# A weighted sum and three graph attention layers: 8 of every 49 columns of rows picked by one-hot products on TensorE

## The chip, the core and the metric

The kernel runs on one core of a Trainium2 chip. The metric is the device time of one execution in microseconds (us). The core has TensorE (PE in the profile, its weight loads as PEld), VectorE (DVE), ScalarE (ACT), GpSimd (POOL) and SyncE (SP). Data lies in DRAM, in SBUF (128 partitions) or in PSUM (8 banks, written by TensorE and read by VectorE and ScalarE). DMA moves data between DRAM and SBUF.

## The reference

Four graph networks run in turn over 6250 nodes of 64 features and 200000 edges sorted by destination: a logsumexp network of three layers, a weighted sum, an attention layer and a graph attention network (GAT) of three layers. The change touches the second and the last. In short:

```
# weighted sum
h   = relu(layer_norm(x))
agg = segment_sum(edge_weight[:, None] * h[src], dst)      # then + h, two linear layers, batch norms
# graph attention, three times
h  = x @ W
e  = leaky_relu((h @ a_src)[src] + (h @ a_dst)[dst], 0.2)
ex = exp(e - segment_max(e, dst)[dst])
out = segment_sum(ex[:, None] * h[src], dst) / segment_sum(ex, dst)   # with a self loop per node
```

What both need is `h[src]`: one row of 64 numbers for each of 200000 edges.

## The kernel before

The edges are cut into 128 chunks of 1568, one to a partition, and each chunk into 32 blocks of T = 49 columns. In a column stands one edge of each partition. The loops over blocks are `for i in 16 pairs, for b in 0, 1`; all tiles with a `b` are double buffers. The stages run one behind the other, with a barrier of all engines between them.

In a block of the weighted sum (`edges_weighted_sum`) or of a graph attention layer (`edges_graph`):

- GpSimd waits until the sums of the block two before are done (`done[b]`), runs the tiny `hold` and then 49 indirect DMAs (`gathers`, L568). Each fetches 128 rows of the node table, one per partition, by the indices in one column of `index`, into `got[b]`.
- VectorE waits for all 49 (`filled[b]`), copies the indices of the block after next (`next_index`, L563), multiplies the rows by their weights (L979; in graph attention L1477, behind the short chain L1467 to L1475 and three exponentials on ScalarE, L1488 to L1490), and runs 64 scans over the 49 columns, one per feature (L983, L1480). A scan adds along the chunk and starts anew where the destination changes. It then signals `done[b]`.
- SyncE stores the block's running sums (`record64`, `record66`). A later stage, `collect`, gathers from them each node's last sum.

TensorE does nothing in these block loops. The rows of the table are laid out by node `128 j + p`, with j from 0 to 48. Before the block loop of a graph attention layer GpSimd also runs 49 scatters (L1415) into `by_first`. In the sources the order of each engine is written by hand, and semaphores tie the engines; nothing reorders it.

## Time and profile before

| | us |
|---|---|
| median of 3 runs | 19930.67 (19922.66 to 19933.18) |
| the profiled execution | 19947.43 |
| its span in the trace | 19945.7 |
| GpSimd busy | 13995.7 (70%) |
| VectorE busy | 10415.5 (52%) |
| TensorE busy | 7281.3 (37%) |
| ScalarE busy | 2119.0 (11%) |

The page's picture in 40 slices of 499 us shows the stages. The logsumexp layers fill slices 1 to 13, the weighted sum the next four, the attention layer slices 19 to 26 (there TensorE is busy and its granted clock is high), and the three graph attention layers the last 14:

```profile
PE   4555344444555200037988889840000100010000
DVE  5777566655666422226888888852333333333333
POOL 5777477766777477745777777727777677767776
PEclk6555555555555555557999999965555555555555
```

Busy shares are averages over stages with different limits, so each stage is read by itself. A group's mean duration in the lists is that of one instruction from its start to its end; instructions of one engine overlap, so a row of them is timed best from a merged line of the timeline.

### The profile page before, as it was taken

Reading aid. Unit: us, or ns where it says so; the run is one execution under the profiler, and the core shown is the slowest. Engines: PE = TensorE matmul, PEld = TensorE weight load, DVE = VectorE, ACT = ScalarE, POOL = GpSimd, SP = SyncE. Lnnn points to the kernel's source line nnn. Section 1 sums busy time; section 2 is a strip of 40 time slices with the busy share of each in tenths; the row PEclk is TensorE's granted clock in tenths of the full one; section 3 lists DMA queues with packets and bytes.
Section 4 is the critical chain, followed back from the end, with each engine's and each line's share of the span. In section 5 each row is a group of like instructions: output and inputs, shape, how many; then the busy total and the mean of one; then the engine's idle time right before and its main releaser. Section 6 shows DMA issues by size and latency. Waiting matters only on the chain. (4 is left out here: it accounts for less than half of the span.)

```text
span 19945.7 us, 154886 instructions
## 1 busy us (share of the span) xinstructions
PE 7281.3 (37%) x39425; PEld 5013.1 (25%) x39425; DVE 10415.5 (52%) x33054; ACT 2119.0 (11%) x3589; POOL 13995.7 (70%) x14897
## 2 busy tenths in 40 slices
PE   4555344444555200037988889840000100010000
PEld 2333222222222100025777777740000100010000
DVE  5777566655666422226888888852333333333333
ACT  1222222232222100000000000000000000000000
POOL 5777477766777477745777777727777677767776
PEclk6555555555555555557999999965555555555555
DMA  3333233333333211117999999932222222222222
GB/s 92 119 119 118 85 120 120 120 114 94 128 122 122 65 52 52 52 40 175 242 241 242 235 245 239 243 80 50 54 54 54 47 54 54 54 46 54 54 54 57
DMA packets 789626, 2172.83 MB, mean 109 GB/s; under 512 B 340826, under 2 KB 352700, under 8 KB 736876
## 3 DMA queue, kind: packets, MB, share of 16 engines
q1 hardware_dynamic: 179772, 955.73, 14.4%
q0 software_dynamic: 468928, 539.55, 13.0%
q10 hardware_dynamic: 140336, 670.41, 12.7%
q8 instruction: 281, 4.60, 0.1%
q14 instruction: 309, 2.53, 0.0%
HBM read 1298.79 MB, written 865.81 MB: 109 GB/s over the span
## 5 line engine op out<-in xcount | busy, mean ns | idle before, releaser
L568 POOL DMA_INDIRECT got<-table,index x6272 | 5982.1, 954 | 1892.6 <-issue 1890.7
L568 POOL DMA_INDIRECT got<-table_a,index x4704 | 4449.9, 946 | 1419.0 <-issue 1419.0
L563 DVE COPY index<-src_i 128x49 int32 x224 | 49.5, 221 | 7288.6 <-DMA got<-table_a,index 3991.8
L1156 PE MATMUL banks<-c_w,zt 64*128 64x256 f32 x28224 | 3351.7, 390 | 102.8 <-DVE logit L1214 55.0
L1156 PEld LDWEIGHTS banks<-c_w,zt 64*128 64x128 f32 x28224 | 2739.6, 192 | 521.9 <-DVE logit L1214 102.9
L485 PE MATMUL banks<-ident,tail_m 128*64 128x128 f32 (+1 forms) x4 | 1.6, 407 | 6258.8 <-PEq L1538 6200.5
L568 POOL DMA_INDIRECT xg<-table,index x1568 | 1482.2, 945 | 781.8 <-issue 477.6
L641 PE MATMUL banks<-ea,w 64*128 64x256 f32 (+1 forms) x1600 | 945.8, 692 | 2890.2 <-ACT hid L757 2843.0
L568 POOL DMA_INDIRECT qg<-table_q,index x1568 | 1486.9, 948 | 477.9 <-issue 469.7
L662 PE MATMUL banks<-w,hid 128*128 128x256 f32 x3136 | 1632.6, 675 | 0.0
L485 PEld LDWEIGHTS banks<-ident,tail_m 128*64 128x64 f32 (+1 forms) x4 | 0.6, 142 | 6259.7 <-issue 6259.7
L1480 DVE TENSOR_TENSOR_SCAN rec<-banks,rec,got 128x49 f32<-128x49 f32 x6144 | 1306.5, 297 | 3.4
L684 DVE TENSOR_TENSOR_SCAN rec<-banks,rec,got 128x49 f32<-128x49 f32 x6144 | 1305.0, 314 | 0.0
L696 DVE TENSOR_TENSOR_SCAN rec<-banks,rec,got 128x49 f32<-128x49 f32 x5664 | 1203.8, 309 | 186.2 <-ACT got L778 186.2
L641 PEld LDWEIGHTS banks<-ea,w 64*128 64x128 f32 x1600 | 393.6, 305 | 3398.3 <-ACT hid L757 2971.2
L1208 DVE TENSOR_TENSOR zt<-hc,banks 128x1152 f32<-128x1152 f32 x784 | 1063.1, 1357 | 288.4 <-PE banks L1144 149.7
L662 PEld LDWEIGHTS banks<-w,hid 128*128 128x128 f32 x3136 | 918.7, 324 | 479.2 <-issue 341.6
L1249 DVE TENSOR_TENSOR_SCAN rec<-banks,rec 128x56 f32<-128x56 f32 x3712 | 882.9, 332 | 0.0
L487 PE MATMUL banks<-ident,rec 128*64 128x128 f32 x7 | 2.9, 416 | 2064.9 <-PEq L953 2064.9
L476 POOL DMA_INDIRECT collected<-record,last_i x392 | 389.2, 993 | 495.7 <-SPq L465 293.2
L1488 ACT ACTIVATE banks<-banks 128x49 f32<-128x49 f32 x96 | 18.8, 196 | 6065.3 <-DVE banks L1475 6065.3
L764 ACT ACTIVATE net_out<-banks 128x512 f32<-128x512 f32 (+1 forms) x800 | 471.0, 589 | 1489.7 <-PE banks L662 1489.7
(320 smaller groups left out, 9809.9 us busy)
## 6 DMA issues: line engine op xcount, KB each, us to landing
hc<-in_edge ACTq DMA_DIRECT2D x1576, 288.0 KB
record<-rec SPq DMA_DIRECT2D x96, 3136.0 KB, 14.4
wg<-edge_net SPq DMA_DIRECT2D x392, 512.0 KB
record<-rec SPq DMA_DIRECT2D x96, 1617.0 KB, 5.6
edge_net<-net_out ACTq DMA_DIRECT2D x64, 2048.0 KB
record<-rec SPq DMA_DIRECT2D x29, 4032.0 KB, 16.3
got<-table,index POOLq DMA_INDIRECT x6272, 2.4
got<-table_a,index POOLq DMA_INDIRECT x4704, 2.4
```

The costliest lines, as they stand in the source:

```text
L476: nc.gpsimd.indirect_dma_start(collected[:, j, :], None, record, bass.IndirectOffsetOnAxis(ap=at_last[:, j:j + 1], axis=0)).then_inc(recor ...
L563: v.tensor_copy(index, src_i[:, bass.ds((i * 2 + b + 2) * T, T)])
L568: nc.gpsimd.indirect_dma_start(where[:, t, :], None, source, bass.IndirectOffsetOnAxis(ap=index[:, t:t + 1], axis=0)).then_inc(filled, 16)
L641: nc.tensor.matmul(hid_bank[:, 0:w * P], w1[:, :], ea[:, c:c + w, :].rearrange("k c e -> k (c e)"), start=True, stop=True).then_inc(net_hi ...
L662: last = nc.tensor.matmul(out_bank[:, k * 2 * O:(k + 1) * 2 * O], hid[g % 2][:, k * P:(k + 1) * P], w2[:, :], start=False, stop=k == w - 1)
L684: last = v.tensor_tensor_scan(now[:, :, f], flags, got[b][:, :, f], past[:, T - 1, f:f + 1], ALU.add, ALU.max)
L696: last = v.tensor_tensor_scan(now[:, :, D + f], fall[:, :, k], got[b][:, :, f], past[:, T - 1, D + f:D + f + 1], ALU.mult, ALU.add)
L764: s.activation(net_out[:, c:c + w, :].rearrange("p c o -> p (c o)"), out_bank[:, 0:w * 2 * O], ACT.Copy).then_inc(net_out_ready.sem, 1)
L1156: last = nc.tensor.matmul(product[p % 2][:, c, :], zt[p % 2][c * D:(c + 1) * D, k, :], c_w[c * D:(c + 1) * D, k, :], start=k == 0, stop=k ...
L1208: v.tensor_tensor(zt[p % 2][:, :, :], sh[p % AHEAD], along(xt[p % 2], S), ALU.mult).then_inc(z_ready.sem, 1)
L1249: last = v.tensor_tensor_scan(now[:, :, o], fall[:, :, o // DH], now[:, :, o], past[:, T2 - 1, o:o + 1], ALU.mult, ALU.add)
L1480: last = v.tensor_tensor_scan(now[:, :, f], fall[:, :], got[b][:, :, f], past[:, T - 1, f:f + 1], ALU.mult, ALU.add)
```

## The change

In the weighted sum and in the three graph attention layers GpSimd gathers only 41 (`BY_POOL`) of a block's 49 columns. The rows of the other 8 (`BY_PE`) come from the node table in SBUF by products on TensorE, in two groups g of 4 columns (512 edges):

- `split` writes the table once per layer as three bfloat16 parts whose sum is the float32 value.
- A node number is coded in two: its lane with its upper part (`code_lane`), and which of 8 node tiles it is (`code_half`). The codes are worked out on VectorE ahead of the weighted sum's loop, stored in DRAM, and loaded by SyncE block by block (`load`). `spread_codes` brings the lane codes to all partitions of banks 4 and 6, by 8 float32 products.
- `one_hots` (VectorE, 7 instructions for a group) compares them with each partition's number: 512 columns of bfloat16 one-hots for each of 7 uppers.
- `pick` (TensorE) sums parts times one-hots: 25 pairs of node tiles times 3 parts are 75 products of 512 columns, into banks 0 to 3.
- `flags` (VectorE, 4 instructions for a group) multiplies each bank by whether the column's node is in it. Those of group 0 stand among the scans, at scan 26 (12 in graph attention), those of group 1 behind the last scan.
- `to_rows` (TensorE, 16 float32 products for a group) turns and folds this into rows in bank 5, and `land` (ScalarE) copies them into `got` of the next block.

So TensorE picks the 8 columns of block n+1 while VectorE works on block n; the first block's 8 columns are gathered before the loop. In graph attention the source logits of the 8 columns are worked out on VectorE (`scored`, a product and a sum of 8 x 64).

```
+BY_PE, BY_POOL, HALF = 8, T - 8, 4
+UPPERS, PAIRED = -(-NT // 8), 4
+ROWS = P * 14
...
+        class ColumnsByPE:
...
+                self.parts = sb(st, "parts", [P, 3, NT + 1, D], BF16)
+                self.hot = [sb(st, f"hot{g}", [P, UPPERS, HALF * P], BF16) for g in range(2)]
+                self.kept_half = [sb(st, f"kept_half{g}", [P, PAIRED, HALF * P]) for g in range(2)]
+                self.lane = [sb(st, f"lane{k}", [BY_PE, P]) for k in range(2)]
+                self.half = [sb(st, f"half{k}", [P, BY_PE * P]) for k in range(2)]
+                self.code, self.rows = [bank[4], bank[6]], bank[5][:, 0:HALF * D]
...
+            def load(self, sp, first_row, n):
+                k = n % 2
+                sp.dma_start(self.lane[k][:, :], code_lane[bass.ds(first_row, BY_PE), :]).then_inc(self.codes_here[k].sem, 16)
+                sp.dma_start(self.half[k][:, :], code_half[0:1, bass.ds(first_row * P, BY_PE * P)].to_broadcast([P, BY_PE * P])).then_inc(self.codes_here[k].sem, 16)
...
+            def split(self, v, table_rows, rest, part, sig):
+                v.memset(self.parts[:, :, NT, :], 0.0)
+                step(v, v.tensor_copy(self.parts[:, 0, 0:NT, :], table_rows), sig, 1)
+                step(v, v.tensor_tensor(rest, table_rows, self.parts[:, 0, 0:NT, :], ALU.subtract), sig, 2)
+                step(v, v.tensor_copy(self.parts[:, 1, 0:NT, :], rest), sig, 3)
+                v.tensor_tensor(self.parts[:, 2, 0:NT, :], rest, self.parts[:, 1, 0:NT, :], ALU.subtract).then_inc(part.sem, 1)
+            def spread_codes(self, pe, times, k):
+                pe.wait_ge(self.codes_here[k].sem, times)
+                for g in range(2):
+                    for t in range(HALF):
+                        at = g * HALF + t
+                        last = nc.tensor.matmul(self.code[g][:, t * P:(t + 1) * P], ident[0:BY_PE, at:at + 1].to_broadcast([BY_PE, P]),
+                                                self.lane[k][:, :], start=True, stop=True)
+                    last.then_inc(self.spread.sem, 1)
...
+                with pe.Fori(0, PAIRS) as i:
+                    for b in range(2):
+                        for g in range(2):
+                            self.pick(pe, i, b, g)
+                        self.spread_codes(pe, i * 32 + 32 * (b + 1), b)
+                        for g in range(2):
+                            self.to_rows(pe, i, b, g)
+            def pick(self, pe, i, b, g):
+                for u in range(UPPERS):
+                    pe.wait_ge(self.hot_ready.sem, i * (4 * UPPERS) + ((2 * b + g) * UPPERS + u + 1))
+                    pairs = [w for w in range(PAIRED) if 8 * u + 2 * w < NT]
+                    for k in range(3):
+                        for w in pairs:
+                            if u == 0 and k == 0 and g == 1:
+                                pe.wait_ge(self.flagged.sem, i * 16 + (8 * b + self.turn(w) + 1))
+                            j = 8 * u + 2 * w
+                            stop = k == 2 and j + 8 >= NT
+                            last = nc.tensor.matmul(bank[w][:, :], self.parts[:, k, j:j + 2, :].rearrange("p j f -> p (j f)"), self.hot[g][:, u, :],
+                                                    start=u == 0 and k == 0, stop=stop)
+                            if stop:
+                                last.then_inc(self.picked.sem, 1)
...
+            def turn(self, w):
+                return (w - 1) % PAIRED
+            def to_rows(self, pe, i, b, g):
+                pe.wait_ge(self.flagged.sem, i * 16 + (8 * b + 4 * g + 4))
+                pe.wait_ge(self.landed.sem, i * 4 + (2 * b + g + 2))
+                for t in range(HALF):
+                    for w in range(PAIRED):
+                        last = nc.tensor.matmul(self.rows[:, t * D:(t + 1) * D], self.kept_half[g][:, w, t * P:(t + 1) * P], fold[:, :],
+                                                start=w == 0, stop=w == PAIRED - 1)
+                last.then_inc(self.folded.sem, 1)
+            def one_hots(self, v, i, b, g):
+                v.wait_ge(self.spread.sem, i * 4 + (2 * b + g + 1))
+                for u in range(UPPERS):
+                    v.tensor_scalar(self.hot[g][:, u, :], self.code[g], lanes[:, u:u + 1], None, ALU.is_equal).then_inc(self.hot_ready.sem, 1)
+            def flags(self, v, i, b, g):
+                v.wait_ge(self.folded.sem, i * 4 + (2 * b + g + 1))
+                for n in range(PAIRED):
+                    w = (n + 1) % PAIRED
+                    v.wait_ge(self.picked.sem, i * 16 + (8 * b + 4 * g + n + 1))
+                    v.scalar_tensor_tensor(self.kept_half[g][:, w, :], self.half[1 - b][:, g * HALF * P:(g + 1) * HALF * P], halves[:, w:w + 1],
+                                           bank[w][:, :], ALU.is_equal, ALU.mult).then_inc(self.flagged.sem, 1)
+            def land(self, s, i, b, g, got, done):
+                s.wait_ge(self.folded.sem, i * 4 + (2 * b + g + 3))
+                if g == 0:
+                    s.wait_ge(done.sem, i + (b + 1))
+                at = BY_POOL + g * HALF
+                s.activation(got[:, at:at + HALF, 0:D], self.rows.rearrange("p (t f) -> p t f", f=D), ACT.Copy).then_inc(self.landed.sem, 1)
...
+                        g.iota(lanes_i[:, 0, :], pattern=[[P, UPPERS]], base=0, channel_multiplier=1).then_inc(numbered.sem, 1)
+                        gathers(g, index[:, 0, BY_POOL:T], got[0][:, BY_POOL:T, :], filled[0].sem, table)
                         with g.Fori(0, PAIRS) as i:
                             for b in range(2):
                                 g.wait_ge(pool.sem, pool.base + 2 * i + b)
                                 g.wait_ge(done[b].sem, i + 1)
                                 hold(g).then_inc(pool.sem, 1)
-                                gathers(g, index[:, b, :], got[b], filled[b].sem, table)
+                                gathers(g, index[:, b, 0:BY_POOL], got[b][:, 0:BY_POOL, :], filled[b].sem, table)
...
                         with v.Fori(0, PAIRS) as i:
                             for b in range(2):
+                                by_pe.one_hots(v, i, b, 0)
+                                by_pe.one_hots(v, i, b, 1)
                                 v.wait_ge(done[1 - b].sem, i + b + 1)
...
-                                v.wait_ge(filled[b].sem, 16 * T * (i + 1))
+                                v.wait_ge(filled[b].sem, i * (16 * BY_POOL) + (16 * (BY_POOL if b else T)))
+                                v.wait_ge(by_pe.landed.sem, i * 4 + (2 * b + 2))
                                 next_index(v, index[:, b, :], i, b)
                                 v.tensor_tensor(got[b][:, :, :], got[b][:, :, :], over(weight_t, D), ALU.mult).then_inc(vec.sem, 1)
                                 v.wait_ge(vec.sem, vec.base + 4 * i + 2 * b + 2)
                                 v.wait_ge(kept[b].sem, 16 * i + 16)
                                 for f in range(D):
+                                    if f == 26:
+                                        by_pe.flags(v, i, b, 0)
                                     last = v.tensor_tensor_scan(rec[b][:, :, f], cont_t, got[b][:, :, f], rec[1 - b][:, T - 1, f:f + 1], ALU.mult, ALU.add)
                                 last.then_inc(done[b].sem, 1)
+                                by_pe.flags(v, i, b, 1)
...
+                                sp.wait_ge(by_pe.flagged.sem, i * 16 + (8 * b + 8))
+                                by_pe.load(sp, i * (2 * T) + ((b + 3) * T + BY_POOL), b + 3)
...
+                        by_pe.split(v, hw, agg, parted, parting)
...
+                                link(1, v.tensor_tensor(scored[:, :, :], got[b][:, BY_POOL:T, 0:D], along(a_src, BY_PE), ALU.mult))
+                                link(2, v.tensor_reduce(got[b][:, BY_POOL:T, D], scored[:, :, :], X, ALU.add))
+                                link(3, v.tensor_tensor(raw[:, :], got[b][:, :, D], ade[:, bass.ds((i * 2 + b) * T, T)], ALU.add))
...
+                                    if f == 12:
+                                        by_pe.flags(v, i, b, 0)
...
```

GpSimd in the weighted sum, one turn of the loop (`got0_4` and `got1_4` are the two buffers of rows). Before:

```order
L960 REGISTER_ALU [waits pool_done]
L558 TENSOR_TENSOR holder_1<-holder_1 128x1 [waits sum_record_ready0]
L568 DMA got0_4<-table,index_4 128x64 x49
L958 REGISTER_ALU
L558 TENSOR_TENSOR holder_1<-holder_1 128x1 [waits sum_record_ready1,pool_done]
L568 DMA got1_4<-table,index_4 128x64 x49
```

Now:

```order
L1090 REGISTER_ALU [waits pool_done]
L566 TENSOR_TENSOR holder_1<-holder_1 128x1 [waits sum_record_ready0]
L685 DMA got0_4<-table,index_4 128x64 x41
L1088 REGISTER_ALU
L566 TENSOR_TENSOR holder_1<-holder_1 128x1 [waits sum_record_ready1,pool_done]
L685 DMA got1_4<-table,index_4 128x64 x41
```

Eight indirect DMAs fewer stand in each block, behind the same waits.

TensorE in the weighted sum, from the end of the first group's products of a block to the first product of the next block (before, TensorE has no row here). Now:

```order
L645 MATMUL banks<-hot0_1,parts_1 128x512 [waits sum_hot_ready]
L645 MATMUL banks<-hot0_1,parts_1 128x512 x2
...
L645 MATMUL banks<-hot1_1,parts_1 128x512 [waits sum_flagged]
...
L621 MATMUL banks<-lane0_1,ident_1 128x128 [waits sum_codes_here0]
L621 MATMUL banks<-lane0_1,ident_1 128x128 x7
L655 ISA [waits sum_flagged]
L658 MATMUL banks<-fold_1,kept_half0_1 128x64 [waits sum_landed]
...
L658 MATMUL banks<-fold_1,kept_half1_1 128x64 [waits sum_landed]
L658 MATMUL banks<-fold_1,kept_half1_1 128x64 x15
L637 REGISTER_ALU
L645 MATMUL banks<-hot0_1,parts_1 128x512 [waits sum_hot_ready]
```

The second group waits for the flags of the first (its banks are the same), and the next block's picks stand behind the folding of this one.

VectorE in the weighted sum, at a block's rows. Before:

```order
L563 COPY index_4<-src_i_1 128x49
L979 TENSOR_TENSOR got0_4<-got0_4,banks 128x3136
L980 REGISTER_ALU
L981 ISA [waits vec_done]
L983 SCALAR_TENSOR_TENSOR rec0_4<-banks,rec1_4,got0_4 128x49 [waits sum_record_stored0]
L983 SCALAR_TENSOR_TENSOR rec0_4<-banks,rec1_4,got0_4 128x49 x63
```

Now:

```order
L571 ISA [waits sum_landed,sum_rows_here0]
L571 COPY index_4<-src_i_1 128x49
L1142 TENSOR_TENSOR got0_4<-got0_4,banks 128x3136
...
L1148 SCALAR_TENSOR_TENSOR rec0_4<-banks,rec1_4,got0_4 128x49 x25
L671 REGISTER_ALU [waits sum_folded]
L672 SCALAR_TENSOR_TENSOR kept_half0_1<-half1_1,halves_1,banks 128x512 [waits sum_picked]
...
L1148 SCALAR_TENSOR_TENSOR rec0_4<-banks,rec1_4,got0_4 128x49 x38
L671 REGISTER_ALU [waits sum_folded]
L672 SCALAR_TENSOR_TENSOR kept_half1_1<-half1_1,halves_1,banks 128x512 [waits sum_picked]
```

Behind the landed rows, the first group's flags now stand inside the scans, and the second group's between the last scan and the next block's one-hots.

## Rows read from the trace of the kernel before

**Rows 1.** Costliest groups of the page: busy us, mean ns, idle before and releaser.

```profile
L568 POOL DMA_INDIRECT got<-table,index x6272 | 5982.1, 954 | 1892.6 <-issue 1890.7
L568 POOL DMA_INDIRECT got<-table_a,index x4704 | 4449.9, 946 | 1419.0 <-issue 1419.0
L563 DVE COPY index<-src_i 128x49 int32 x224 | 49.5, 221 | 7288.6 <-DMA got<-table_a,index 3991.8
```

**Rows 2.** Timeline, one block of the weighted sum: start us, us, what, idle before.

```profile
7139.95 0.20 POOL L558 TENSOR_TENSOR holder<-holder 128x1 f32<-128x1 f32 x1
...
7142.05 0.19 DVE L563 COPY index<-src_i 128x49 int32 x1 [44.08 <-DMA got<-table,index]
7142.15 3.41 DVE L979 TENSOR_TENSOR got<-got,banks 128x3136 f32<-128x3136 f32 x1
...
7145.60 13.61 DVE L983 TENSOR_TENSOR_SCAN rec<-banks,rec,got 128x49 f32<-128x49 f32 x64
...
7201.20 0.21 POOL L558 TENSOR_TENSOR holder<-holder 128x1 f32<-128x1 f32 x1
```

**Rows 3.** Timeline, one block of the first graph attention layer.

```profile
13802.00 0.23 DVE L563 COPY index<-src_i 128x49 int32 x1 [41.14 <-DMA got<-table_a,index]
...
13808.20 13.61 DVE L1480 TENSOR_TENSOR_SCAN rec<-banks,rec,got 128x49 f32<-128x49 f32 x64
```

**Rows 4.** Timeline, matmuls: 49 bfloat16 products of 128 columns; 49 float32 products of 64.

```profile
1107.96 5.42 PE L650 MATMUL banks<-hot_lo,hot_hi 128*49 128x128 bf16 x49 [2.02 <-DVE hot_lo L712]
...
8767.52 21.14 PE L499 MATMUL banks<-chain,select 128*128 128x64 f32 x98 [8.86 <-DMA select<-selection]
```

**Rows 5.** Windows: stretch, its us, busy of PE, PEld, DVE, ACT, POOL (instructions), PEclk, DMA, GB/s.

```profile
1110.40:1113.80 3.40, 3.40 (x31) 3.10 (x28) 0.00 (x0) 0.00 (x0) 2.49 (x4) 0.54 0.94 400
1113.80:1117.20 3.40, 0.29 (x2) 0.00 (x0) 0.00 (x0) 0.00 (x0) 2.77 (x4) 0.96 1.03 431
8768.00:8788.00 20.00, 20.00 (x95) 20.00 (x95) 5.63 (x9) 10.42 (x47) 15.43 (x16) 0.50 0.12 26
2240.00:2246.00 6.00, 6.00 (x57) 6.00 (x55) 0.15 (x1) 5.95 (x28) 4.70 (x5) 1.00 0.20 57
13237.00:13247.80 10.80, 10.11 (x92) 9.91 (x90) 3.53 (x9) 4.08 (x8) 0.00 (x0) 0.97 0.00 0
13251.20:13258.00 6.80, 6.80 (x31) 5.40 (x29) 1.03 (x3) 1.77 (x3) 0.00 (x0) 0.51 0.00 0
9124.00:13049.00 3925.00, 3510.00 (x28864) 2833.83 (x28866) 3239.53 (x8314) 59.21 (x98) 2968.22 (x3135) 0.95 0.98 239
```

**Rows 6.** Groups by shape, VectorE and ScalarE reading PSUM: busy us, mean ns, idle.

```profile
L764 ACT ACTIVATE net_out<-banks 128x256 f32<-128x256 f32 x32 | 12.3, 383 | 54.4 <-PE banks L662 54.4
...
L290 DVE TENSOR_SCALAR select<-banks,chan_f 128x512 f32<-128x512 f32 x12 | 9.0, 751 | 11.6 <-PE banks L307 11.6
...
L439 DVE COPY q_nodes<-banks 128x512 f32<-128x512 f32 x12 | 8.3, 692 | 28.9 <-PE banks L417 28.9
```

**Rows 7.** Timeline, GpSimd beside VectorE with both inputs in SBUF.

```profile
13498.72 3.42 DVE L1453 TENSOR_TENSOR_SCAN ade<-cont,firsts 128x1568 f32<-128x1568 f32 x1
13498.95 3.96 POOL L568 DMA_INDIRECT got<-table_a,index  x1 [0.31 <-issue]
```

**Rows 8.** Timeline, the end of the weighted sum's block loop.

```profile
8731.48 0.94 POOL L568 DMA_INDIRECT got<-table,index  x1 [0.30 <-issue]
8734.11 0.19 DVE L563 COPY index<-src_i 128x49 int32 x1 [43.51 <-DMA got<-table,index]
...
8757.04 0.13 PEld L487 LDWEIGHTS banks<-ident,rec 128*64 128x64 f32 x1 [2064.97 <-issue]
```

More of the change, by code:

```diff
@@ L961, in _ @@
                                 hold(g).then_inc(pool.sem, 1)
-                                gathers(g, index[:, b, :], got[b], filled[b].sem, table)
+                                gathers(g, index[:, b, 0:BY_POOL], got[b][:, 0:BY_POOL, :], filled[b].sem, table)
+                    @block.tensor
+                    def _(pe):
+                        by_pe.prime(pe, None)
+                        pe.wait_ge(constants.sem, 2)
+                        pe.wait_ge(parted.sem, 1)
+                        by_pe.program(pe)
+                    @block.scalar
+                    def _(s):
+                        by_pe.prime(None, s)
+                        with s.Fori(0, PAIRS) as i:
+                            for b in range(2):
+                                for g in range(2):
+                                    by_pe.land(s, i, b, g, got[1 - b], done[1 - b])
                     @block.vector
@@ L1476, in _ @@
+                                link(7, v.tensor_tensor(fall[:, :], fall[:, :], neg_t[:, :], ALU.add))
                                 v.wait_ge(act.sem, act.base + 2 * i + b + 1)
[L1477 to L1478 removed]
+                                link(8, v.tensor_tensor(got[b][:, :, 0:D], got[b][:, :, 0:D], over(p_wide, D), ALU.mult))
@@ L1490, in _ @@
                                 s.activation(p[:, :], p[:, :], ACT.Exp).then_inc(act.sem, 1)
+                                for g in range(2):
+                                    by_pe.land(s, i, b, g, got[1 - b], done[1 - b])
                     @block.sync
@@ L1498, in _ @@
                         start_count(sp, kept)
+                        for n in (1, 2):
+                            by_pe.load(sp, n * T + BY_POOL, n)
                         with sp.Fori(0, PAIRS) as i:
```

99 lines of the change are left out of this document (87 added, 12 removed).

## The prediction

> **What bounds the kernel now.** The page's list of costliest groups comes first: the gathers hold GpSimd for 0.95 us each with 0.30 us of issue behind each, and VectorE waits 7289 us in all for rows to land [rows 1]. Then the timeline of one block [rows 2]. GpSimd comes to its `hold` every 61.25 us, which is 49 gathers of 1.250 us with nothing between. VectorE starts when the rows are there, multiplies, scans for 13.61 us and is done 17.2 us after its start; it then idles about 44 us. Graph attention is the same with a longer start: 6.2 us from the rows to the first scan [rows 3]. So in these four layers (4 x 32 blocks, some 7840 us of the span) the number of gathers sets the time. TensorE idles there.
>
> **What the change takes away.** A layer issues 8 + 32 x 41 = 1320 gathers in place of 1568, so 248 fewer, 992 in four layers. At 1.250 us each that is -1240 us, and a block lasts 41 x 1.250 = 51.3 us. This holds only while everything else fits in 51.3 us.
>
> **What it adds on VectorE.** A block gets 14 one-hot instructions and 8 flag instructions of 512 elements from PSUM. Alone such an instruction lasts 0.69 to 0.75 us [rows 6]; in a row they start closer, as the scans do (0.213 us apart [rows 2]). I take 0.62 us, between 0.53 and 0.75: 22 x 0.62 = 13.6 us. With some 18 us of old work that is 32 us in the weighted sum, and with 1.4 us for `scored` and its sum 35 us in graph attention. It fits into the 44 us of idle time, less the 10 that a block loses. The one-hots stand ahead of the wait for rows, so they lie in that wait.
>
> **What it adds on TensorE.** This is the part that no row shows as such, and it has two prices, since the granted clock has two levels. A bfloat16 product of 128 columns takes 5.42 / 49 = 0.11 us at 0.54 of full speed [rows 4, 5]; so 512 columns take four times 0.107, 0.43 us at 1.2 GHz and 0.215 at 2.4. A float32 product of 64 columns stands as two records, 21.14 us for 98 [rows 4], so 0.43 us at 1.2 GHz, and 2 x 6.00 / 57 = 0.21 at 2.4 [rows 5]. A block then costs: picks 2 x 75 products, 32.2 us fast or 64 slow; spreading 8 products, 1.7 or 3.5; folding 32 products, 6.7 or 13.8. With about 1.5 us for the two handovers (a flag instruction of 0.62 us, a `land` of 0.38 [rows 6]) the round is **42 us fast and 83 us slow**. The bound is 51.3.
>
> Which clock? A dense burst of 49 bfloat16 products ran at the low level, and right behind it the granted clock was 0.96 [rows 5]. In the attention stage, with PE busy 3510 of 3925 us, it was 0.95 [rows 5]. So 16 us of unbroken 512-column products should get the high level after their first few us. Against that stand the float32 products of 64 columns: 20 us of them, PE busy without a gap, stayed at 0.50, and in another stage the clock fell from 0.97 to 0.51 though PE was busy all through [rows 5]. The folding is such work. I expect the clock to fall during it and the next block's picks to start low. A start at the low level costs some 5.4 us at half speed (the burst's length [rows 4]), a loss of 2.7 us, and the folding perhaps 3 more: 42 + 2.7 + 3 = 48 us. If TensorE also idles between the groups, the second group starts low too: 50.5 us. Both are under 51.3, by little. I take it that the gathers still set the pace.
>
> The order within the block allows it. Count from the landing of the rows. Group 0's flags begin at 3.55 + 26 x 0.213 = 9.1 us in the weighted sum [rows 2], at 6.2 + 1.4 + 12 x 0.213 = 10.2 in graph attention [rows 3], and end 2.5 us later. Picks of group 1 run from about 12.5 to 29 or 31, spreading and folding to 40 or 42, the next group 0 to 58 or 61. It is wanted at 51.3 + 9.1 = 60.4. If it is late by some us VectorE waits, but `done` then comes at about 25 us instead of 21, where GpSimd wants it at 51.3: there is room. Queued behind VectorE's new waits in its scans are only the rest of the scans and `done`; behind TensorE's wait for flags only its own work; behind SyncE's wait for the flags the load of codes, wanted a block later. On ScalarE `land` stands behind the exponentials and is ready for the next ones.
>
> **Side costs.** First, a VectorE instruction with two SBUF inputs holds up GpSimd: a gather beside a scan of 3.42 us lasted 3.96 instead of 0.94 us [rows 7], so 0.88 of the instruction's length. `scored` is such a one, about 0.62 us, once per block in 96 blocks. It costs 0 to 0.55 us each; I take 0.4, +38 us. The two subtractions of `split` (3136 elements, twice the elements of that scan's 1568; as that scan and the 3.41 us product [rows 2, 7] show, about 3.4 us each) cost 2 x 3.0 us per layer, the casts and the code arithmetic 0 to 10. I take 37 us in four layers, between 0 and 65.
>
> The Trainium skill, "SBUF — State Buffer", section "Who interferes with whom", says that a VectorE instruction with two SBUF inputs contends with GpSimd instructions that read SBUF, and infers that descriptor generation is not stalled by it. By that rule these terms would be 0 and the time 75 us lower. The trace speaks against the inference: the gather of 3.96 us.
>
> The product from PSUM does not hold GpSimd up: through the 3.41 us of L979 the gathers go on at their pace, 49 in 61.25 us [rows 2]. One-hots and flags read PSUM, so I charge nothing for them.
>
> Second, the end of each layer. The last block's picks have no gathers to hide behind. Before, 22.9 us pass from the last rows to the next stage [rows 8]; now the flags of group 0 (11.6), picks (16 to 19), spreading, folding and landing must end, 38 to 50 us. I take 43, so +20 us, in four layers **+80** (60 to 110). At a layer's start stand 10 code instructions of 896 elements (under 1 us each, by the 3.41 us of 3136 [rows 2]), the 4 of `split` (3.4 each), 14 one-hots and two short DMA trips, some 45 us in all, beside the first block's 61 us of gathers: nothing on the path.
>
> **The sum.** -1240 + 38 + 37 + 80 = -1085 us. From the profiled execution, 19947, that is 18862; it lay 17 us above the median, so **18845** for the median. With the bounds of these terms the case spans 18770 to 18960.
>
> **The rivals.**
>
> *TensorE sets the pace, at mixed clock.* Both groups start low (2 x 2.7), folding (13.8) and spreading (3.5) run low altogether: 32.2 + 5.4 + 13.8 + 3.5 + 1.5 = 56.4 us. That is 5.1 us over the gathers in 31 x 4 blocks, +630: 19475. A round of 53 us gives +210, 19055. For it speaks the clock that stayed at 0.50 through dense 64-column products [rows 5]; against it that a round without idle time keeps the second group warm. Chance 0.16.
>
> *The clock stays low (the other side).* If the picks run at 1.2 GHz, a round takes 83 us against 61.25 before: (83 - 61.25) x 31 x 4 = +2700, and 22,700 with the ends. It decides at a round of 61.25 us, which is a bit over half of all TensorE work at the low level. Against it: the rise behind the 49 products. Chance 0.07.
>
> The Trainium skill, "TensorE: Matmul & The Clock Gate", section "HAM oscillation — how this bites in real kernels", describes a kernel whose bursts of matmuls stand between waits and each run at the low clock. Taken whole, that rule makes our groups, which also stand between waits, run low throughout: this rival, 22,700. A burst of 5.42 us did start low, but its end found the clock risen [rows 4, 5]; no row here shows such a loop.
>
> *VectorE's new instructions hold up the gathers.* The flags read one SBUF tensor, one SBUF scalar and PSUM. If they held GpSimd as two SBUF inputs do, 8 x 0.62 x 0.88 = 4.4 us a block, +540: 19390. If the one-hots did too, 12 us a block, more than the 10 saved: about 20,300. Rows 2 speak against both. Chance 0.05.
>
> **Chances.** Forecast 0.70 (18770 to 18960), mixed clock 0.16, low clock 0.07, held gathers 0.05 (a third of it slower), 0.02 for others. Below 18770 I see little. To leave out no more than 2 in 10 the range goes into the mixed case, to 19250. About 0.2% is what a measurement of this kernel can tell. Faster 0.90, same 0.01, slower 0.09.
>
> **What would show it.** Right: `hold` every 51.3 us in all four layers; GpSimd with 992 gathers fewer, of 0.94 us; VectorE's longest wait still for gathered rows; granted clock near 1.0 in the picks and lower around the folding; the span from the last rows to the next stage some 20 us longer. Wrong: `hold` waiting for `done`, VectorE waiting at its flags for PE with the gathers long landed (mixed or low clock), gathers lasting 1.2 us or more beside flags.

## The result, and the profile after

| | before | after |
|---|---|---|
| median of 4 runs, us | 19931.92 (19922.66 to 19951.08) | **18805.72** (18790.3 to 18816.01) |
| profiled execution, us | 19947 | 18814.93 |
| its span, us | 19945.7 | 18813.2 |

The ratio is 0.9433, with a 95% interval of 0.9417 to 0.945. The forecast was 18845, so it was 39 us too high.

The costliest groups of the page answer to [rows 1]; the last three are the new work on TensorE and VectorE (columns: count, then busy us and mean ns, then idle before and its releaser):

```profile
L685 POOL DMA_INDIRECT got<-table,index x6024 | 5759.5, 956 | 1816.6 <-issue 1816.1
L645 PE MATMUL banks<-hot,parts 128*128 128x512 bf16 x19200 | 4502.8, 399 | 507.0 <-DVE kept_half L672 507.0
L685 POOL DMA_INDIRECT got<-table_a,index x3960 | 3746.7, 946 | 1192.1 <-issue 1191.3
...
L571 DVE COPY index<-src_i 128x49 int32 x224 | 49.0, 219 | 3179.7 <-DMA got<-table,index 2229.2
...
L658 PE MATMUL banks<-fold,kept_half 128*128 128x64 f32 x8192 | 1429.1, 356 | 70.7 <-ACT got L680 70.7
...
L672 DVE SCALAR_TENSOR_TENSOR kept_half<-half,halves,banks 128x512 f32<-128x512 f32 x1024 | 696.0, 743 | 900.6 <-PE banks L645 881.8
...
L665 DVE TENSOR_SCALAR hot<-banks,lanes 128x512 bf16<-128x512 f32 x1792 | 1191.0, 744 | 17.2 <-PE banks L621 17.2
```

There are 248 + 744 = 992 gathers fewer, each as long as before, with the same 0.30 us behind it. VectorE's wait for rows fell from 7289 to 3180 us, and a new wait stands beside it: 882 us for TensorE's picks.

The timeline of one weighted sum block answers to [rows 2] (start us, us, engine, line, what; the gathers and the weight loads are left out):

```profile
7508.68 0.20 POOL L566 TENSOR_TENSOR holder<-holder 128x1 f32<-128x1 f32 x1
7510.29 0.22 DVE L571 COPY index<-src_i 128x49 int32 x1 [8.85 <-DMA got<-table,index]
7510.43 3.41 DVE L1142 TENSOR_TENSOR got<-got,banks 128x3136 f32<-128x3136 f32 x1
7513.87 5.58 DVE L1148 TENSOR_TENSOR_SCAN rec<-banks,rec,got 128x49 f32<-128x49 f32 x26
7521.70 2.72 DVE L672 SCALAR_TENSOR_TENSOR kept_half<-half,halves,banks 128x512 f32<-128x512 f32 x4 [2.25 <-PE banks L645]
...
7524.48 16.36 PE L645 MATMUL banks<-hot,parts 128*128 128x512 bf16 x75 [1.74 <-DVE kept_half L672]
...
7539.80 2.72 DVE L672 SCALAR_TENSOR_TENSOR kept_half<-half,halves,banks 128x512 f32<-128x512 f32 x4 [7.34 <-PE banks L645]
7540.77 2.04 PE L621 MATMUL banks<-lane,ident 8*128 8x128 f32 x16
7542.44 9.30 DVE L665 TENSOR_SCALAR hot<-banks,lanes 128x512 bf16<-128x512 f32 x14
...
7559.93 0.20 POOL L566 TENSOR_TENSOR holder<-holder 128x1 f32<-128x1 f32 x1
```

`hold` comes every 51.25 us here. Over the 31 periods of a graph attention layer the mean is 51.26 us, and none is longer than 51.30. So GpSimd never waits for `done`, and the gathers set the pace. VectorE still waits for rows last (8.85 us). It also waits 2.25 and 7.34 us for TensorE's picks at its two groups of flags, and that moves nothing in the period.

Windows over one graph attention block show the granted clock (columns as in [rows 5]):

```profile
14200.00:14216.90 16.90, 12.42 (x58) 5.44 (x56) 11.98 (x29) 0.48 (x3) 13.08 (x15) 0.94 0.18 28
14217.00:14221.40 4.40, 4.40 (x11) 1.60 (x12) 4.40 (x22) 0.00 (x0) 3.18 (x5) 0.50 0.14 23
14221.60:14235.40 13.80, 13.80 (x65) 6.22 (x63) 7.08 (x32) 0.00 (x0) 10.45 (x12) 1.00 0.45 148
14237.60:14243.40 5.80, 5.80 (x33) 5.76 (x32) 5.80 (x10) 0.00 (x0) 4.56 (x5) 0.60 0.43 120
14244.20:14251.00 6.80, 6.80 (x33) 6.80 (x34) 2.44 (x5) 0.00 (x0) 5.15 (x6) 0.50 0.17 28
14251.20:14255.80 4.60, 4.60 (x12) 1.63 (x11) 0.67 (x2) 0.38 (x1) 3.82 (x5) 0.50 0.16 29
14256.00:14269.00 13.00, 13.00 (x62) 5.93 (x61) 8.79 (x23) 0.48 (x3) 9.70 (x11) 1.00 0.15 26
```

In this block both groups of picks start at 1.2 GHz, with 11 products at 0.43 us each, and go on at 2.4 GHz; in the folding the clock falls to 1.2 GHz. Not every block is like it. Of the 128 blocks, group 0 starts low in 119, for 4 to 11 products. Group 1 starts low in 53 and runs all of its 75 products at the high level in the other 75, as at 7524.48 above, where they take 16.36 us. What stood before it tells the two kinds apart: TensorE had idled 1.74 us in each of the 75 blocks, and 2.3 us or more in each of the 53. The mean granted clock in the loops of all four layers is 0.86 to 0.87.

**Where the time went**, by the first and the last gather of each layer, in us:

| | before | after | difference |
|---|---|---|---|
| weighted sum | 1958.7 | 1656.2 | -302.5 |
| graph attention, three layers | 1962.6, 1961.8, 1961.9 | 1652.3, 1652.1, 1652.2 | -929.7 |
| last gather to the next stage's first | 26.2, 29.4, 29.5, 29.5 | 50.0, 48.2, 51.8, 50.4 | +85.8 |
| the 49 scatters ahead of each attention layer | 61.3, 61.8, 61.8 | 67.6, 68.0, 67.0 | +17.7 |
| everything else | | | -3.8 |
| span | 19945.7 | 18813.2 | -1132.5 |

A graph attention layer gave 310 us, the weighted sum 7.6 less: its first block lasted 58.1 us, since its `split` runs beside gathers. In the other layers `split` runs beside the scatters. The times of this table are those of the two profiled executions.

### The profile page after: what moved, and what is told of

Its sections match the earlier page's. It is cut to its first block and busy times, and to the rows that moved or that the text cites. A ratio compares the mean times of both kernels' runs of the same rounds, so it can differ in the third digit from the quotient of the medians.

```text
span 18813.2 us, 221894 instructions
## 1 busy us (share of the span) xinstructions
PE 13439.9 (71%) x68945; PEld 8580.3 (46%) x68945; DVE 12474.5 (66%) x36096; ACT 2220.2 (12%) x3853; POOL 13088.0 (70%) x13910
## 3 DMA queue, kind: packets, MB, share of 16 engines
q0 software_dynamic: 437184, 506.22, 13.6%
## 5 line engine op out<-in xcount | busy, mean ns | idle before, releaser
L685 POOL DMA_INDIRECT got<-table,index x6024 | 5759.5, 956 | 1816.6 <-issue 1816.1
L645 PE MATMUL banks<-hot,parts 128*128 128x512 bf16 x19200 | 4502.8, 399 | 507.0 <-DVE kept_half L672 507.0
L685 POOL DMA_INDIRECT got<-table_a,index x3960 | 3746.7, 946 | 1192.1 <-issue 1191.3
L645 PEld LDWEIGHTS banks<-hot,parts 128*128 128x128 bf16 x19200 | 1970.2, 103 | 3002.4 <-DVE kept_half L672 569.9
L658 PE MATMUL banks<-fold,kept_half 128*128 128x64 f32 x8192 | 1429.1, 356 | 70.7 <-ACT got L680 70.7
L658 PEld LDWEIGHTS banks<-fold,kept_half 128*128 128x128 f32 x8192 | 1384.0, 267 | 107.7 <-ACT got L680 92.2
L672 DVE SCALAR_TENSOR_TENSOR kept_half<-half,halves,banks 128x512 f32<-128x512 f32 x1024 | 696.0, 743 | 900.6 <-PE banks L645 881.8
L665 DVE TENSOR_SCALAR hot<-banks,lanes 128x512 bf16<-128x512 f32 x1792 | 1191.0, 744 | 17.2 <-PE banks L621 17.2
```

What stands on the lines that cost most here:

```text
L645: last = nc.tensor.matmul(bank[w][:, :], self.parts[:, k, j:j + 2, :].rearrange("p j f -> p (j f)"), self.hot[g][:, u, :], start=u == 0 an ...
L658: last = nc.tensor.matmul(self.rows[:, t * D:(t + 1) * D], self.kept_half[g][:, w, t * P:(t + 1) * P], fold[:, :], start=w == 0, stop=w == ...
L665: v.tensor_scalar(self.hot[g][:, u, :], self.code[g], lanes[:, u:u + 1], None, ALU.is_equal).then_inc(self.hot_ready.sem, 1)
L685: nc.gpsimd.indirect_dma_start(where[:, t, :], None, source, bass.IndirectOffsetOnAxis(ap=index[:, t:t + 1], axis=0)).then_inc(filled, 16)
```

## The experiments

Seven kernels with one edit each, one with a larger size of the same edit, and two that put two edits together. Periods are those from `hold` to `hold`.

### The weighted sum alone

`edges_graph` is that of before; all else is the changed kernel.

```
-                                gathers(g, index[:, b, 0:BY_POOL], got[b][:, 0:BY_POOL, :], filled[b].sem, table_a)
+                                gathers(g, index[:, b, :], got[b], filled[b].sem, table_a)
```

> The new columns stand in the weighted sum alone; the three graph attention layers are those of before. If the layers add up by themselves, this one brings what it brought in the full change: 302.5 us less from its first to its last gather, 23.8 us more behind its last gather, so about 279 us less than before, 19653. In a period of 51.3 us from hold to hold in the weighted sum and 61.35 us in graph attention. If the four layers shared something (a cost that the change pays once, or a clock that one layer leaves to the next), it comes out more than 20 us away from that.

Measured: 19659.0 us (19649.83 to 19662.54), ratio 0.9862, 0.9846 to 0.9879. The weighted sum took 1656.2 us from first to last gather and 46.4 behind it, the attention layers 1962.7, 1962.1 and 1962.1. The layers add up by themselves.

### Two parts instead of three

```
-                    for k in range(3):
+                    for k in range(2):
```

> The third bfloat16 part of each row is left out (100 products of 512 columns a block instead of 150), so rows carry 16 bits instead of 24. Theory, gathers set the pace: the hold period stays 51.27 us, only the last picks behind the last gather get shorter, by 25 products x 0.216 us = 5.4 us in four layers: about 18785. TensorE's busy share in the loops falls from 94% to some 74%, and VectorE's wait of about 2 us for the picks of group 0 goes. Rival, TensorE has a share in the pace (its round is a tie with the gathers): the first block of the weighted sum, which lasted 58.1 us, and the 7.6 us lost there come back too, some 18775; the period itself can't go below 41 x 1.25 = 51.25 us in either. Should the clock fall because TensorE is less busy, the products last 0.43 us: 100 x 0.43 + 17 = 60 us a block, +1080.

Measured: 18775.45 us (18768.99 to 18796.96), ratio 0.942. The period in graph attention is 51.29 us. TensorE had a third fewer picks and the pace did not move. What fell are the ends: 42.7, 42.1, 42.1 and 44.5 us from the last gather to the next stage's first, 29 us less in all, which is the whole gain of some 30. The clock did not collapse either, though TensorE now waits long ahead of the second of a block's two bursts of 50 products (timeline; here that burst, then the next block's first of one attention block):

```profile
14204.46 13.15 PE L645 MATMUL banks<-hot,parts 128*128 128x512 bf16 x49 [15.76 <-DVE kept_half L672]
...
14228.87 12.89 PE L645 MATMUL banks<-hot,parts 128*128 128x512 bf16 x49 [0.22 <-DVE hot L665]
```

(49 of each burst's 50 products are on record.) At 1.2 GHz such a burst would take 21 us, at 2.4 GHz 10.7. The first one shown starts low after the 15.8 us of idle time and then rises; the mean granted clock of the loops is 0.76 to 0.80. The 58.2 us of the weighted sum's first block stayed, so that stall isn't TensorE's.

### The third part twice

200 products a block; the third part is added twice.

```
-                    for k in range(3):
+                    for n, k in enumerate((0, 1, 2, 2)):
```

> The products of the third part are issued twice (200 products of 512 columns a block instead of 150), so the output is not the reference's. This measures how much room TensorE had. 50 more products are 10.8 us at the high clock (0.216 each). Theory A, of the prediction: TensorE's own round was 48 to 50.5 us, so it becomes 58.8 to 61.3 us against gathers of 51.25, +7.6 to +10.1 us a block, +940 to +1250 over 124 blocks: 19750 to 20060. Theory B, a tie: in the trace after, the start of group 0's flags drifts against the hold by only some 0.03 us a block while VectorE waits for the picks, so TensorE's own round is 51.24 us: it becomes 62.0, +10.8 us a block, +1340 and some 20 more at the ends: about 20170. VectorE then waits at its flags, and hold waits for done.

Measured: 19808.72 us (19793.17 to 19824.27), ratio 0.9937. Now GpSimd waits, 7 us in this block (timeline):

```profile
14346.83 0.19 POOL L566 TENSOR_TENSOR holder<-holder 128x1 f32<-128x1 f32 x1 [7.06 <-DVE rec L1678]
...
14391.16 2.72 DVE L672 SCALAR_TENSOR_TENSOR kept_half<-half,halves,banks 128x512 f32<-128x512 f32 x4 [10.80 <-PE banks L645]
```

Most of the first four or five blocks of each layer still take 51.3 us, then the period is mostly 58.1 to 61.2. Over the last 20 blocks its mean is 59.2, 59.2, 59.0 and 58.9 us in the four layers. Less 50 x 0.216 = 10.8 for the added products at the high level, that is a round of 48.1 to 48.4 us. The time lies in the range of theory A and under the 20170 of the tie.

### Four columns not fetched

37 gathers a block, four columns left at zero.

```
+FETCHED = 37
...
-                                gathers(g, index[:, b, 0:BY_POOL], got[b][:, 0:BY_POOL, :], filled[b].sem, table_a)
+                                gathers(g, index[:, b, 0:FETCHED], got[b][:, 0:FETCHED, :], filled[b].sem, table_a)
```

> Four of the 41 gathered columns of each block are not fetched but stay zero (37 gathers a block; TensorE and VectorE do all that they did), so the output is not the reference's. Gathers then allow 37 x 1.25 = 46.25 us. If the gathers alone set the pace: -5.0 us x 124 = -620, about 18185. If TensorE's round was 48 to 50.5 us as predicted: 18410 to 18720. If TensorE is tied with the gathers at 51.24 us: no change, about 18800, hold waits for done, and the gathered rows lie ready long before VectorE comes to them.

Measured: 18404.01 us (18401.29 to 18406.72), ratio 0.9232. The gathers alone would allow 46.25 us. The mean period of the last 20 blocks is 47.9, 47.9, 48.3 and 48.2 us, and VectorE waits 1403 us in all at its flags. (The time is a little under the range, since most of the first ten blocks of a layer still take 46.3 us.) Two roads, by more work and by less gathering, give the same round of TensorE: **48 us, 3 us under the gathers**.

Why, then, did it look like a tie in the changed kernel? The page's rows for TensorE there:

```profile
L646 PE MATMUL banks<-hot,parts 128*128 128x512 bf16 x18816 | 4346.5, 392 | 394.3 <-DVE kept_half L673 355.8
...
L659 PE MATMUL banks<-fold,kept_half 128*128 128x64 f32 x8192 | 1261.6, 327 | 70.7 <-ACT got L681 70.7
```

Per block, over 128 blocks, the folding takes 9.9 us here and 11.2 in the changed kernel. The picks take 34.7 us here (18816 of the 19200 are on record) and 35.2 there; the idle time ahead of them is 3.1 and 4.0. That is 2.7 of the 3.2 us. The second group shows it best. With 37 gathers, and with 200 products too, TensorE idles only 1.74 or 1.75 us ahead of it in 124 of 128 blocks, and in just these it runs at the high level throughout. In the changed kernel TensorE comes early and idles longer in 53 blocks, and in just those it starts low. So a round that has time to spare gets the high clock less often and fills most of that time: TensorE's busy share of 94% (windows over the loops) hid the room it had.

### Eight columns not fetched, two parts

33 gathers a block, eight columns left at zero, and the third part left out.

```
+FETCHED = 33
...
-                    for k in range(3):
+                    for k in range(2):
```

> Eight of the 41 gathered columns are not fetched (they stay zero, 33 gathers a block) and the third bfloat16 part is left out, so the output is not the reference's. It asks what comes behind the gathers and TensorE. Gathers allow 41.25 us. TensorE's round with 37 gathers was 47.9 to 48.3 us; with 50 products fewer it is 37.3 at 0.216 each. VectorE is busy 34 us of a block and waits some 2 for ScalarE. So if nothing else is hidden: 41.27 us, -10.0 x 124 = -1240 from the run with two parts (18779 profiled), about 17540. If TensorE falls to the low clock for lack of work: a round of 50 us or more, 18600. If VectorE's chain, which I can't see in full, is longer than its busy time: between, e.g. 44 us, 17880.

Measured: 17507.08 us (17506.08 to 17508.07), ratio 0.8779. The period is 41.29 us in all attention layers. In 85 of the 96 attention blocks VectorE waits for the gathered rows last, 5.3 us in the mean:

```profile
14017.75 0.20 POOL L567 TENSOR_TENSOR holder<-holder 128x1 f32<-128x1 f32 x1
14019.43 0.19 DVE L572 COPY index<-src_i 128x49 int32 x1 [4.46 <-DMA got<-table_a,index]
```

In the other 11 the columns of TensorE come last, and the period stays. So with this little work on TensorE the gathers still set the pace, and VectorE, with all of its work, would allow some 4 us less again (an estimate from that wait). The time lies 33 us under the 17540 expected.

### The last block written out

The loops run over 15 pairs; the last pair stands by itself, and its second block has no one-hots, flags, picks, spreading, folding, landing or code loads. The cut shows TensorE's part; the other engines' loops are written out in the same way.

```
-                with pe.Fori(0, PAIRS) as i:
-                    for b in range(2):
+                def pair(i):
+                    for b in range(2 if not isinstance(i, int) else 1):
...
+                with pe.Fori(0, PAIRS - 1) as i:
+                    pair(i)
+                pair(PAIRS - 1)
```

> The last block of each of the four layers is written out by itself, and its part without the one-hots, the picks, the spreading, the folding, the landing and the load of codes, all of which serve a block that does not exist. Theory, the ends of the layers wait for this unused work: from the last gather to the next stage's first 50 us go back to 26 in the weighted sum and to 29.5 in graph attention, -24 -19 -22 -21 = -86 us: about 18720. Rival, the instruction fetch of the longer program or the first turn after the loop costs something: only -60 to -75.

Measured: 18737.62 us (18726.55 to 18744.78), ratio 0.9396, 0.9383 to 0.9409; the changed kernel had 0.9433. So it gives 74 us by the ratios. From the last gather to the next stage's first it takes 26.1, 30.9, 30.9 and 30.9 us. The wait ahead of the first collecting gather behind the first attention layer, in the changed kernel and here:

```profile
14915.83 0.94 POOL L484 DMA_INDIRECT collected<-record,last_i  x1 [47.29 <-POOLq L1745]
```

```profile
14879.32 0.94 POOL L484 DMA_INDIRECT collected<-record,last_i  x1 [29.95 <-SPq L473]
```

The ends alone gave 50.0 + 48.2 + 51.8 + 50.4 - 26.1 - 3 x 30.9 = 81.6 us. What the changed kernel computes there is the picks of a block 33 that nobody reads.

### The split through PSUM

```
-                step(v, v.tensor_copy(self.parts[:, 0, 0:NT, :], table_rows), sig, 1)
-                step(v, v.tensor_tensor(rest, table_rows, self.parts[:, 0, 0:NT, :], ALU.subtract), sig, 2)
+                rest = banks[:, 0:NT * D].rearrange("p (j f) -> p j f", f=D)
+                step(v, v.tensor_copy(rest, table_rows), sig, 1)
+                step(v, v.tensor_copy(self.parts[:, 0, 0:NT, :], rest), sig, 2)
+                step(v, v.tensor_tensor(rest, rest, self.parts[:, 0, 0:NT, :], ALU.subtract), sig, 3)
```

TensorE's first two products, which write bank 5, move behind the split, since the split now writes that bank too.

> The split of the table into its three parts copies the table to PSUM first, so that neither subtraction reads two SBUF tensors (one copy of 3136 elements more on VectorE, four layers; the order of the primes on TensorE follows). Theory, two SBUF inputs hold up GpSimd: the 49 scatters beside the split of each graph attention layer go back from 67.6 us (mean of three) to 61.5 or 62, -18 us, and the stalled gathers of the weighted sum's first block lose some 3 to 7 us of 58.1: in all -20 to -25, about 18783. Rival, the length of any VectorE instruction holds GpSimd up, or the casts to bfloat16 do: scatters stay at 67 us or more, the time within 5 us of 18806.

Measured: 18780.98 us (18768.83 to 18788.55), ratio 0.9419, 0.9406 to 0.9432. By the ratios that is 28 us less than the changed kernel, a size at which the two intervals overlap; the traces decide. By them the scatters take 61.7 us in each layer, 17.5 less in all, and the weighted sum from first to last gather 5.5 less: 23 us. In the changed kernel each subtraction holds one scatter, and the casts hold none:

```profile
13169.51 3.35 DVE L611 CAST parts<-own 128x3136 bf16<-128x3136 f32 x1
13172.90 3.42 DVE L612 TENSOR_TENSOR hc<-own,parts 128x3136 f32<-128x3136 f32 x1
13173.17 4.00 POOL L1595 DMA_INDIRECT by_first<-alphas,first_i  x1 [0.30 <-issue]
...
13176.36 3.42 DVE L613 CAST parts<-hc 128x3136 bf16<-128x3136 f32 x1
...
13179.81 3.42 DVE L614 TENSOR_TENSOR parts<-hc,parts 128x3136 bf16<-128x3136 f32 x1
13180.02 4.06 POOL L1595 DMA_INDIRECT by_first<-alphas,first_i  x1 [0.30 <-issue]
```

The groups of the scatters, changed kernel first, then the split through PSUM:

```profile
L1595 POOL DMA_INDIRECT by_first<-alphas,first_i x147 | 161.7, 1100 | 44.7 <-issue 43.9 <-POOL holder L566 0.8
```

```profile
L1597 POOL DMA_INDIRECT by_first<-alphas,first_i x147 | 144.3, 981 | 44.7 <-issue 43.9 <-POOL holder L566 0.8
```

Before the change it was 979 ns. The weighted sum's first block fell from 58.1 to 51.6 us.

### `scored` moved against the gathers

A reduction from one SBUF tensor, whose result is overwritten, stands ahead of `scored`, first of 490 elements, then of 931.

```
+                                v.tensor_reduce(raw[:, :], got[b][:, :, 0:10], X, ALU.add)
                                 link(1, v.tensor_tensor(scored[:, :, :], got[b][:, BY_POOL:T, 0:D], along(a_src, BY_PE), ALU.mult))
```

> A reduction of 490 elements from one SBUF tensor (about 0.66 us, its result is overwritten) stands ahead of scored in each of the 96 graph attention blocks, so that scored runs some 0.7 to 0.9 us later against the gathers. Theory A, the phase decides: a gather is held only when the two-input instruction is already running as it starts; in the changed kernel scored always starts some 0.2 us behind a gather's start and is over before the next. Moved, it runs across the next start: gathers stretched by 0.2 to 0.5 us a block, hold period 51.5 to 51.8, +20 to +50 us, 18825 to 18855. Theory B, an instruction as short as 0.68 us never holds a gather: period 51.27, the time unchanged. Should the block's start lock itself again so that scored stands clear, that looks like B in the period, and only the positions in the trace tell.

Measured: 18802.12 us (18792.85 to 18818.21), ratio 0.9431. `scored` now runs over the start of a gather in 93 of 96 blocks, by 0.15 us at the median, and that gather lasts some 0.02 us longer. Once 0.28 us were left, and the gather took some 0.15 more (the 0.10 for 0.28 in the next expectation is misread):

```profile
13521.61 0.68 DVE L1662 TENSOR_TENSOR scored<-got,vecs 128x512 f32<-128x512 f32 x1
13522.01 1.10 POOL L685 DMA_INDIRECT got<-table_a,index  x1 [0.30 <-issue]
```

The stretched gathers speak for theory A, with a size far below its range. The time and the period can't tell: it is 51.29 to 51.31 us against 51.26, and kernels with `scored` in its place had up to 51.29.

> The same extra reduction ahead of scored, of 931 elements instead of 490 (about 1.1 us), so that scored starts some 0.1 us ahead of a gather's start instead of 0.53 us, and covers nearly all of its first 0.57 us. With 490 elements scored overlapped 93 gathers by 0.14 us at the median and stretched them by 0.02 us, by 0.10 where it overlapped 0.28. Theory, only what overlaps a gather's start holds it: now some 0.57 us overlap, a stretch of 0.40 to 0.47 us a block, hold period 51.70, +41 us over 96 blocks: about 18845. Rival, short instructions are absorbed whatever their place: stretch under 0.1 us, under 18815.

Measured: 18846.81 us (18843.69 to 18851.65), ratio 0.9454, 0.944 to 0.9469. The mean period of the last 20 blocks is 51.70, 51.72 and 51.75 us. That is 41 us more than the changed kernel, as theory A said. Two blocks of this one run show what decides; first `scored` 0.07 us ahead of the gather's start, then 0.02 us behind it:

```profile
17097.31 1.11 DVE L1661 TENSOR_REDUCE raw<-got 128x49 f32<-128x931 f32 x1
17098.35 0.68 DVE L1662 TENSOR_TENSOR scored<-got,vecs 128x512 f32<-128x512 f32 x1
17098.42 1.42 POOL L685 DMA_INDIRECT got<-table_a,index  x1 [0.30 <-issue]
```

```profile
14090.96 0.94 POOL L685 DMA_INDIRECT got<-table_a,index  x1 [0.30 <-issue]
14090.98 0.70 DVE L1662 TENSOR_TENSOR scored<-got,vecs 128x512 f32<-128x512 f32 x1
```

The edge isn't sharper than that: in two blocks of this run `scored` began 0.01 and 0.02 us ahead, lasted 0.73 and 0.74 us itself, and the gather lasted 0.94 and 0.95. In the changed kernel `scored` always lies behind the start, by 0.04 us or more:

```profile
14203.74 0.94 POOL L685 DMA_INDIRECT got<-table_a,index  x1 [0.30 <-issue]
14203.89 0.68 DVE L1661 TENSOR_TENSOR scored<-got,vecs 128x512 f32<-128x512 f32 x1
```

### Both repairs

The last block written out and the split through PSUM, together.

> The last block written out by itself and the split through PSUM, both. Measured alone they gave 18738 and 18781 beside 18806 for the changed kernel; in ratios to before 0.9396 and 0.9419 beside 0.9433, so 74 and 28 us. They touch different places (end and start of a layer), so the sum is -102 us: ratio 0.9382, about 18705. If one takes the other's cover (a quicker start that only moves a wait), -75 us or less: 18730.

Measured: **18706.77 us** (18705.88 to 18723.09), ratio 0.9384, 0.9371 to 0.9396. The ends are 26.1, 30.9, 30.9 and 30.9 us, the scatters 61.7, 61.5 and 62.0, the weighted sum's first block 51.7. It is the best kernel of this study, 99 us below the changed one.

## Why the prediction was right

Its terms beside the traces, in us:

| term | predicted | measured |
|---|---|---|
| 992 gathers fewer | -1240 | -1240 (310 a layer where nothing stalls) |
| `scored` holds gathers | +38 | 0 |
| `split` and the code arithmetic | +37 | +25 (7.6 and 17.7) |
| the ends of the layers | +80 | +86 |
| everything else | 0 | -4 |
| sum | -1085 | -1133 |

The sum is 48 us off by the profiled executions and 39 by the medians.

**What bounds the kernel** was right and stayed so: 41 gathers of 1.250 us make the period, and the runs with 37 and 33 gathers moved it at once.

**TensorE's round**, taken as 48 us (50.5 if the second group starts low), was 48.1 to 48.4 in the run with more products and 47.9 to 48.3 in the one with fewer gathers. Its parts hold in the main. A low start costs at most 2.4 us where 2.7 was taken (18.77 against 16.36 us), and 1.6 in the mean of group 0. The folding runs low in part, and where TensorE idles longer between the groups the second starts low too. The room of 3 us was real and narrow: 50 more products, 10.8 us of work, made the period 7.7 us longer. With a round of 48 us the rival of the mixed clock (53 to 56 us) is out.

**VectorE's new work** was 9.30 + 2 x 2.72 = 14.7 us a block for 13.6 taken, at 0.67 us an instruction in a row for 0.62. Neither one-hots nor flags held a gather: gathers last 946 ns as before. That rival is out.

**The low clock** as a rival is out as well. The run with two parts has bursts behind 15.8 us of idle time, and they pay only at their start. The Trainium skill, "TensorE: Matmul & The Clock Gate", section "HAM oscillation — how this bites in real kernels", describes bursts of about 2 us that stay low from wait to wait. These bursts are 13 to 18 us long. The trace agrees with the page on the low start (119 of 128 first groups), and shows that what matters here is how much of the burst is left behind it.

**The step that failed** is the term for `scored`: "It costs 0 to 0.55 us each; I take 0.4, +38 us". It cost nothing. The row it was built on [rows 7] shows a scan that began 0.23 us ahead of its gather; I took from it that the two need only run at the same time. The moved `scored` shows the condition: the VectorE instruction must be running when the gather starts. Then it holds the gather for what is left of it, less about 0.13 us (0.61 left, 0.48 longer; 0.28 left, 0.15 longer; 0.15 left, 0.02 longer). Behind the start, it costs nothing at all. The term is small beside the -1240 us of the gathers, so the forecast stayed near; it is most of the 48 us by which the sum missed. VectorE starts a block when a row has landed, at a fixed place of the gathers' beat of 1.25 us, so `scored` missed the next start in all 96 blocks. With the reduction ahead of it the term appeared, at +41 us: nearly the +38 of the prediction, but in another kernel. That the changed kernel escapes it is luck of the phase: `scored` begins 0.14 us behind a gather's start at the median.

The Trainium skill, "SBUF — State Buffer", section "Who interferes with whom", says that the order of issue decides who blocks, and not the shape of the operation. I had weighed only that page's inference about descriptor generation. The pair of blocks above agrees with the rule on order where VectorE is first: 0.48 us for 0.09 us of shift. Where the gather is first, `scored` was not held (0.70 us). The inference is wrong here: 4.00 and 4.06 us for scatters of 0.98, and 0.98 again with one input in PSUM. By the inference all the side costs would be 0; they were 25 us.

**`split`** was mis-sized by 12 us. Seven of the eight subtractions held one gather or scatter for 3.0 to 3.2 us and the eighth, which began 0.82 us ahead of its scatter, for 2.5; the 24 us are nearly all of the 25. The 13 us that I had added for casts and code arithmetic were not there.

**The ends** were 86 for 80, inside 60 to 110. But their cause was put too kindly: the prediction took them as the price of work that must end. It is work for a block that doesn't exist, and one written-out block removes 82 us.

**Three figures of the working** don't come out as they stand. The bounds of its four terms give 18751 to 18919 us and not 18770 to 18960; the measured 18806 lies in both. A round of 61.25 us needs (61.25 - 42) / (83 - 42) = 0.47 of TensorE's work at the low level, a little under half and not over it. And the high price of a 64-column float32 product, 0.21 us, was read from the stretch at 2240 [rows 5], whose products have 128 columns. Here 16 products of 64 columns took 3.79 us at the high level, 0.24 each, so the fast round was taken 0.9 us too short.

## What to carry to other kernels

When a pipelined loop prepares a block ahead, its last turn prepares one that nobody reads. Where each turn hid that work, the end of the loop pays it in full: here 20 us a layer, 7% of what the change brought. Before an engine is called the next bound, change its load by a known amount in both directions: 94% busy hid 3 us of room, since the clock had filled it. Where an instruction of one engine can hold another engine's, compare the starts: that the two run at the same time doesn't yet mean that one waits.

## What the runs showed of the hardware that was not expected

- A two-input VectorE instruction of 0.68 us costs GpSimd's gather 0.48 us when it begins 0.07 us ahead of it and nothing when it begins 0.02 us behind. The gather, in turn, hardly held VectorE: `scored` lasted 0.68 us ahead of it and 0.69 to 0.72 where it began up to 0.03 us behind.
- Casts of 3136 elements from one SBUF tensor (3.35 and 3.42 us) held neither gathers nor scatters. But an instruction with one SBUF input can: a comparison of 1568 elements (L1638, 0.96 us) began 0.14 us ahead of a scatter, and that took 1.66 us instead of 0.97, again what was left less 0.13.
- With slack, TensorE's granted clock fell by itself: 0.86 to 0.87 in the changed kernel, 0.92 in a stretch of 1200 us of the weighted sum's loop with 50 products more per block, 0.79 there with 50 fewer. The second group of picks stayed high behind 1.74 us of idle time and started low behind 2.3 us or more. Which of the foldings runs low (3.8 us for 16 products at the high level, 7.1 at the low) changes from block to block. What decides that was not tried and stays open.
